# A four-layer hybrid block on one core: weights and rows loaded in another order, three norms and one shift on other engines, the last group stored in three pieces

## Chip, core and metric

The kernel runs on one core of one Trainium2 chip. The metric is the device time of one execution in microseconds (us), the median of several runs. All data is 32-bit floating point. The engines are TensorE (PE in the rows; its weight loads are PEld), VectorE (DVE), ScalarE (ACT), GpSimd (POOL) and SyncE (SP), which here only issues transfers.

## What is computed

The input x has 2 x 1024 rows of 128. Four residual layers follow one another, each on the layer-normalised rows (mean removed, divided by the deviation):

```python
x = x + attn_a(norm(x))   # linear attention, 16 heads of 8; q and k through elu + 1
x = x + ffn(norm(x))      # base product + bias, and LoRA experts: top 2 of 10 logits, 8 of them real, rank 16
x = x + attn_b(norm(x))   # chunks of 128 rows: causal softmax inside a chunk, plus q @ (sum of k^T v of the chunks before), times a sigmoid gate, then Wo
x = x + ffn(norm(x))      # the same weights as the second layer
```

## The kernel before

**Tiles and groups.** The 2048 rows are 16 tiles of 128 rows, kept in SBUF as `xs`. Four tiles are a group; groups 0 and 1 are the first batch, 2 and 3 the second. Nearly every step works on one group, and is called by its name and group number, as `xT0:1`.

**Orders written out by hand.** Each engine runs its own list of stages in order: `PE_TEXT` (L42), `ACT_ORDER` (L57), `DVE_ORDER` (L65), `POOL_ORDER` (L75). A number behind @ in `PE_TEXT` is the PSUM bank that the stage fills. Engines wait for one another by semaphores that count stages, so a stage late in one list holds back all that stands behind it there. TensorE also waits, before it fills a bank, until the last stage in it has been read (`take`, L624).

**Loading.** SP issues the rows (L267 to L271): group 0 as two halves of two tiles, groups 1 to 3 as one transfer each, then the biases. ScalarE issues the weights (L369 to L372): w_lin, w_qk, w_vgo, w_ffn. Meanwhile TensorE runs 16 idle products on a tile of ones (L659), and only then w_lin (L663), w_qk (L675) and the rest of the weight stages, which remove the mean from the weights.

**First layer.** VectorE makes the statistics of every tile (L480, L484), GpSimd turns the variance into the inverse deviation (L289, L290), ScalarE multiplies the rows by it into `xn` (norm0h for the halves of group 0, L395; norm0 for groups 1 to 3, L400), TensorE transposes (xT0h, xT0), and then come k, q, their feature maps (ScalarE L382, L383, VectorE L489), the sums over rows (kx), and lin_out.

**Middle.** The second layer has z, choose, args, exps, pick, weigh, hT, base, lora. The third begins with stats2 (VectorE, then GpSimd) and norm2. Its shift `nshift` = 0.125 - mean x inverse deviation is made on VectorE by two instructions on 128 x 4 elements (L551, L553), and ScalarE applies scale and shift (L405). Then come gram, u, scores, softmax, gate, val, att_out; GpSimd adds up the gram matrices (L306) and the bias to the rows (L296).

**End.** The fourth layer repeats the second. ffn_out1 (VectorE, L498) finishes groups 0 to 2; group 3 is finished in two halves, base_last and lora_last on TensorE and last on VectorE (L587). SP stores each as soon as VectorE is through (L272 to L276). Of the four tiles of group 3, each half of two is one store.

Of the kernel before, what the change touches and what calls it, by code (L numbers as in the profile page):

```python
# [863 lines left out]
```

## Time and profile before

| what | value |
|---|---|
| median of 3 runs | 114.67 us (114.35 to 114.77) |
| the profiled execution's own time | 114.27 us |
| its span, first to last instruction | 112.5 us |
| TensorE busy | 105.7 us, 94% of the span |
| VectorE, ScalarE, GpSimd busy | 71%, 55%, 48% |
| mean granted TensorE clock | 0.998 of full speed |

Times in the rows are us from the start of the span. Matmuls overlap in the pipeline, and their busy time counts the overlap once as busy without telling how full the engine is. A 32-bit product of 128 x 128 has two records in the trace, a transpose one. "[1.32 <-DMA xs<-in_x]" behind a row is the idle time of the engine before it and what ended that.

### The profile page before, as it was taken

The numbers are of one execution on the slowest core, as the hardware profiler recorded it, in microseconds if no ns is written. First come the engines' busy times: TensorE is split into PE (matmuls) and PEld (weight loads), VectorE is DVE, ScalarE is ACT, GpSimd is POOL, SyncE is SP. The second block draws the span as 40 slices with busy tenths as digits, with TensorE's granted clock in tenths as the row PEclk, the third lists the DMA queues.
The fourth block names the chain that finished last, engine by engine and source line by source line (L and its number), as shares of the span: only waits on it lengthen the run. The fifth ranks groups of instructions, "written<-read, shape, count | busy, mean of one in ns | idle before, by whom it ended". The sixth has DMA issues, their size and how long they took to land.

```text
span 112.5 us, 2357 instructions
## 1 busy us (share of the span) xinstructions
PE 105.7 (94%) x740; PEld 89.5 (80%) x740; DVE 80.2 (71%) x371; ACT 62.1 (55%) x164; POOL 54.0 (48%) x102
## 2 busy tenths in 40 slices
PE   6998999999999899979999999999999999999980
PEld 6996778897998799963867699883788858999970
DVE  0249514586998999999738989589708278968991
ACT  0419999986333622467995494986492530252220
POOL 6656950000896049778808406983042620796000
PEclk9999999999999999999999999999999999999999
DMA  2896000000000000000000000000000000000054
GB/s 49 209 404 251 0 0 0 6 3 0 0 3 0 6 0 0 6 0 6 0 0 0 0 6 0 0 0 0 0 0 0 9 0 0 0 0 0 0 213 165
DMA packets 2171, 3.75 MB, mean 33 GB/s; under 512 B 240, under 2 KB 880, under 8 KB 2160
## 3 DMA queue, kind: packets, MB, share of 16 engines
q1 hardware_dynamic: 1584, 2.49, 6.6%
q10 hardware_dynamic: 576, 1.12, 2.8%
q8 instruction: 6, 0.10, 0.3%
q14 instruction: 5, 0.04, 0.1%
HBM read 2.56 MB, written 1.05 MB: 32 GB/s over the span
## 4 chain that ended last, share of the span: by engine, by line
PE 54%; issue 14%; DVE 12%; POOL 10%; DMA 6%; SPq 1%; DVEq 0%; POOLq 0%
PE ps L636 13%; PE ps L632 9%; PE ps L641 6%; PE ps L773 6%; DMA xs<-in_x 6%; POOL rstd L290 4%; PE ps L747 4%; PE ps L814 3%; PE ps L828 3%; PE ps L827 3%; DVE st L480 3%; PE ps L808 3%; POOL xs_bias L296 3%; PE ps L760 2%; DVE xs L498 2%
## 5 line engine op out<-in xcount | busy, mean ns | idle before, releaser
L296 POOL TENSOR_TENSOR xs_bias<-xs,bias_all 128x512 f32<-128x512 f32 x12 | 15.6, 1305 | 28.0 <-DVE xs L494 18.6
L480 DVE BATCH_NORM_STATS2 st<-xs 128x6 f32<-128x128 f32 x64 | 13.9, 279 | 5.8 <-DMA xs<-in_x 5.5
L290 POOL TENSOR_TENSOR rstd<-rstd,half_neg 128x4 f32<-128x4 f32 (+1 forms) x17 | 17.0, 1002 | 1.4
L378 ACT ACTIVATE xT<-ps 128x512 f32<-128x512 f32 x15 | 8.9, 600 | 14.0 <-PE ps L632 14.0
L498 DVE SCALAR_TENSOR_TENSOR xs<-ps,rstd,xs_bias 128x128 f32<-128x128 f32 x32 | 8.8, 345 | 1.3 <-PE ps L773 1.1
L306 POOL TENSOR_TENSOR gram<-gram,gram_in 128x128 f32<-128x128 f32 x12 | 5.5, 456 | 8.8 <-ACT gram_in L378 8.0
L747 PE MATMUL ps<-wf,xT 128*128 128x138 f32 x64 | 8.9, 285 | 0.0
L747 PEld LDWEIGHTS ps<-wf,xT 128*128 128x128 f32 x64 | 8.1, 190 | 0.6 <-issue 0.5
L636 PE MATMUL ps<-k,w_vg 128*128 128x512 f32 x16 | 8.0, 602 | 0.0
L636 PE MATMUL ps<-xT,w_vg 128*128 128x512 f32 x16 | 8.0, 600 | 0.0
L378 ACT ACTIVATE ke<-ps 128x512 f32<-128x512 f32 x8 | 4.7, 597 | 5.9 <-PE ps L632 5.9
L611 DVE SCALAR_TENSOR_TENSOR gated<-gate,ps 128x512 f32<-128x512 f32 x8 | 5.5, 684 | 2.9 <-ACT gate L454 2.2
L773 PE MATMUL ps<-wf_in,ke 128*128 128x128 f32 x56 | 7.4, 278 | 0.1
L773 PEld LDWEIGHTS ps<-wf_in,ke 128*128 128x128 f32 x56 | 6.9, 192 | 0.8 <-issue 0.8
L405 ACT ACTIVATE xn<-xs,nshift,rstd 128x128 f32<-128x128 f32 x16 | 6.6, 487 | 1.4 <-DVE nshift L553 1.4
L660 PE MATMUL ps<-idle_rows 128*128 128x128 f32 x32 | 6.3, 386 | 1.1 <-DVE idle_rows L525 1.1
L760 PE MATMUL ps<-wf,xT 128*128 128x128 f32 x56 | 7.1, 276 | 0.0
L660 PEld LDWEIGHTS ps<-idle_rows 128*128 128x128 f32 x32 | 6.1, 298 | 1.1 <-DVE idle_rows L525 1.1
L760 PEld LDWEIGHTS ps<-wf,xT 128*128 128x128 f32 x56 | 6.7, 192 | 0.0
L459 ACT ACTIVATE pr<-pr,nmax 128x128 f32<-128x128 f32 x16 | 6.2, 394 | 0.3 <-DVE nmax L600 0.3
L489 DVE SCALAR_TENSOR_TENSOR k<-ke,k 128x512 f32<-128x512 f32 x4 | 2.9, 724 | 4.7 <-ACT ke L383 4.7
L828 PE MATMUL ps<-vgo_in,gated 128*128 128x128 f32 x32 | 6.2, 275 | 0.0
(132 smaller groups left out, 262.3 us busy)
## 6 DMA issues: line engine op xcount, KB each, us to landing
xs<-in_x SPq DMA_DIRECT2D x3, 256.0 KB, 7.2
out<-xs SPq DMA_DIRECT2D x3, 256.0 KB, 2.7
vgo_in<-in_w_vgo ACTq DMA_DIRECT2D x1, 384.0 KB, 6.9
bias_all<-in_bias SPq DMA_DIRECT2D x1, 384.0 KB, 7.8
qk_in<-in_w_qk ACTq DMA_DIRECT2D x1, 258.0 KB, 5.5
wa_in<-in_w_lin ACTq DMA_DIRECT2D x1, 256.0 KB, 3.6
xs<-in_x SPq DMA_DIRECT2D x2, 128.0 KB, 4.2
out<-xs SPq DMA_DIRECT2D x2, 128.0 KB, 2.2
```

The source lines that it names most:

```text
L290: return pool.tensor_tensor(rstd[:, n, t], rstd[:, n, t], half_neg[:, 0:t.stop - t.start], ALU.pow)
L296: pool.tensor_tensor(xs_bias[:, group(g), :], xs[:, group(g), :], added.unsqueeze(1).broadcast_to([P, TG, P]), ALU.add).then_inc(bias_adde ...
L378: act.activation(dst, tiles_of(kind, n) if src is None else src, ACT.Copy).then_inc(emptied[kind], 1)
L480: dve.bn_stats(st[:, n, i, :], xs[:, i, :]).then_inc(tile_stats, 1)
L498: return dve.scalar_tensor_tensor(xs[:, i, :], product, rstd[:, n, i:i + 1], xs_bias[:, i, :], ALU.mult, ALU.add)
L632: last = pe.transpose(dst[:, P * t:P * t + P], src(TG * g + t), ident[:, :])
L636: pe.matmul(take(kind, n), lhs, rhs, start=True, stop=True).then_inc(filled[kind], 1)
L660: pe.matmul(ps[:, BANKS - 1, 0:P], idle_rows[:, :], idle_rows[:, :], start=True, stop=True)
L747: last = pe.matmul(z_and_logits(f, n)[:, t, 0:ZW], xT[:, TG * n + t, :], wf[:, 0:ZW], start=True, stop=True)
L760: pe.matmul(dst[:, P * t:P * t + P], xT[:, TG * n + t, :], base_w, start=t == 0, stop=False)
L773: last = pe.matmul(bank(f"base{f}", n)[:, P * t:P * t + P], hT[:, TG * n + t, :], lora_b, start=False, stop=t == TG - 1)
L828: last = pe.matmul(cols, gated[:, 1, i, :], w_out[:, 1, :], start=False, stop=True)
```

## The change

Group 0 is loaded in one transfer; w_vgo moves from ScalarE's queue to SP's, behind groups 0 and 1; the biases move from SP's queue to the end of ScalarE's; w_qk is loaded and multiplied before w_lin. The 16 idle products become 8 ahead of w_qk and 3 behind it. norm0 of groups 1 to 3 runs on VectorE, as one tensor_scalar per tile (norm0h stays on ScalarE). The shift of the second norm runs on GpSimd behind stats2, as a product and a tensor_scalar on 128 x 4. Group 3 ends in pieces of 2, 1 and 1 tiles, each with its own TensorE, VectorE and store step. All four orders and the banks are new. What is left out below only renames semaphores, adds `last_piece`, and lets lora_last and base_last loop over a piece's tiles.

```diff
@@ -16,6 +16,7 @@
 LAST = GROUPS - 1
+PIECES = (2, 1, 1)
 H = 16
@@ -29,7 +30,7 @@
 BANKS = 8
-IDLE_PRODUCTS = 16
+IDLE_PRODUCTS = {0: 8, 1: 3}
@@ -40,44 +41,44 @@
 PE_TEXT = """
-w_lin:0@0 w_qk:0@1 xT0h:0@2 xT0h:1@3 w_m:0@4 k:0@5 w_ffn:0@6 xT0:1@7 w_vg:0@0 q:0@2 k:1@1 q:1@3 kx:0@5 xT0:2@6
-xT0:3@7 kx:1 k:3@0 k:2@1 q:2@3 kxT:0@7 den:0@6 den:1@5 kvT:0@4 kx:2@2 kvo:0@0 rden:0@1 q:3@7 rden:1@6
-lin_out:0@3 lin_out:1@4 xT1:0@5 kx:3 xT1:1@0 z0:0@6 z0:1@3 den:2@1 base0:0@5 den:3@2 kxT:1@0 base0:1@1 kvT:1@0
-hT0:0@2 rden:2@6 kvo:1@7 lora0:0 hT0:1@0 rden:3@2 lin_out:2@3 lin_out:3@4 xT1:2@7 lora0:1 z0:2@5 xT1:3@0
-base0:2@2 z0:3@3 base0:3@7 xT2:0@1 gram:0@0 u:0@1 gate:1@0 gate:0@1 scores:0@0 hT0:2@5 xT2:1@6 cross:0@1
-gram:1@0 gate:3@5 gate:2@6 lora0:2 pT:0@5 u:1@0 wT:0 scores:1@6 val:0@5 hT0:3@2 val:1@0 cross:1@1 lora0:3
-att_out:0@3 xT2:2@4 pT:1@6 gram:2@2 u:2@5 xT3:0@0 wT:1 scores:2@7 z1:0@3 xT2:3@6 val:2@2 cross:2@5 val:3@0 u:3@1
-gate:7@7 scores:3@2 gate:6@6 pT:2@0 gram:3@1 gate:4@3 wT:2 att_out:1@4 cross:3@7 val:5@2 xT3:1@6 pT:3@0 gate:5@1
-z1:1@3 wT:3 val:4@5 val:6@6 val:7@0 att_out:2@1 att_out:3@2 xT3:2@7 hT1:1@5 hT1:0@6 xT3:3@0 z1:2@3 z1:3@1
-base1:2@7 base1:0@5 base1:1@6 lora1:1 hT1:2@0 lora1:0 lora1:2 hT1:3@3 base_last:1@4 base_last:0@1 lora_last:0
-lora_last:1
+idle:0 w_qk:0@0 idle:1 w_lin:0@1 xT0h:0@2 w_m:0@3 w_ffn:0@4 w_vg:0@5 xT0h:1@6 xT0:1@7 k:0@0 k:1@1 q:1@2 q:0@3
+xT0:2@4 kx:0@6 xT0:3@7 k:2@0 kx:1 k:3@5 kxT:0@1 den:1@2 den:0@4 kvT:0@3 q:2@7 q:3@0 rden:0@6 kvo:0@1 rden:1@5
+kx:2@2 lin_out:0@4 kx:3 lin_out:1@3 kxT:1@7 xT1:0@1 kvT:1@6 xT1:1@0 z0:0@4 den:2@2 z0:1@0 kvo:1@7 den:3@3
+base0:0@6 rden:2@2 base0:1@7 rden:3@3 hT0:0@4 lin_out:2@5 lora0:0 hT0:1@2 xT1:2@4 lin_out:3@0 z0:2@1 base0:2@5
+xT1:3@3 lora0:1 base0:3@6 z0:3@3 xT2:0@0 gram:0@7 gate:1@0 u:0@7 gate:0@0 scores:0@1 hT0:2@2 gram:1@7 xT2:1@0
+lora0:2 gate:2@2 u:1@1 gate:3@7 scores:1@0 pT:0@5 cross:0@2 hT0:3@1 wT:0 cross:1@7 xT2:2@3 gram:2@4 lora0:3
+val:1@5 u:2@0 gate:5@1 pT:1@2 scores:2@4 cross:2@3 wT:1 gate:4@6 val:0@5 xT2:3@0 gram:3@1 att_out:0@2 gate:7@4
+val:2@6 u:3@7 xT3:0@5 val:3@0 scores:3@1 z1:0@6 cross:3@2 pT:2@4 att_out:1@5 wT:2 pT:3@0 gate:6@1 val:4@4
+xT3:1@6 wT:3 z1:1@0 val:7@7 val:6@3 val:5@5 hT1:0@4 att_out:3@6 att_out:2@2 xT3:3@7 hT1:1@3 xT3:2@5 z1:3@0
+z1:2@6 base1:2@4 base1:1@2 lora1:1 base1:0@3 lora1:0 hT1:3@5 hT1:2@0 base_last:0@1 lora_last:0 lora1:2
+base_last:1@6 lora_last:1 base_last:2@7 lora_last:2
 """
 PE_ORDER = stages(" ".join(item.split("@")[0] for item in PE_TEXT.split()))
 BANK = {PE_ORDER[at]: int(item.split("@")[1]) for at, item in enumerate(PE_TEXT.split()) if "@" in item}
 ACT_ORDER = stages("""
-w_lin:0 norm0h:0 norm0h:1 xT0h:0 xT0h:1 norm0:1 k:0 w_ffn:0 xT0:1 norm0:2 norm0:3 k:1 q:1 xT0:3 xT0:2 kx:0 w_m:0
-q:0 k:3 k:2 kxT:0 den:0 q:2 den:1 widen:0 kvo:0 widen:1 q:3 xT1:0 kx:1 xT1:1 z0:0 z0:1 den:2 exps0:0 kxT:1 den:3
-exps0:1 widen:2 hT0:0 kvo:1 widen:3 hT0:1 xT1:2 z0:2 xT1:3 norm2:0 z0:3 xT2:0 gram:0 exps0:2 u:0 gate:1 norm2:1
-gate:0 hT0:2 xT2:1 softmax:0 gate:3 gram:1 gate:2 exps0:3 pT:0 u:1 wT:0 hT0:3 softmax:1 norm2:2 xT2:2 pT:1
-gram:2 u:2 xT3:0 norm2:3 wT:1 z1:0 softmax:2 xT2:3 exps1:0 u:3 gate:7 gate:6 pT:2 gram:3 softmax:3 gate:4 wT:2
-xT3:1 pT:3 gate:5 z1:1 wT:3 exps1:1 xT3:2 hT1:1 hT1:0 xT3:3 z1:2 z1:3 exps1:2 exps1:3 hT1:2 hT1:3
+norm0h:0 w_lin:0 xT0h:0 w_m:0 norm0h:1 w_ffn:0 xT0h:1 xT0:1 k:0 k:1 q:1 xT0:2 q:0 xT0:3 k:2 kx:0 kxT:0 k:3 den:1
+den:0 widen:1 widen:0 q:2 kvo:0 q:3 kx:1 kxT:1 xT1:0 xT1:1 z0:0 den:2 z0:1 kvo:1 widen:2 exps0:0 den:3 widen:3
+exps0:1 hT0:0 hT0:1 xT1:2 z0:2 xT1:3 norm2:0 exps0:2 z0:3 xT2:0 gram:0 gate:1 u:0 norm2:1 gate:0 hT0:2 gram:1
+xT2:1 exps0:3 softmax:0 gate:2 u:1 gate:3 pT:0 norm2:2 hT0:3 softmax:1 wT:0 gram:2 xT2:2 u:2 gate:5 pT:1 norm2:3
+gate:4 wT:1 xT2:3 gram:3 softmax:2 gate:7 u:3 xT3:0 z1:0 softmax:3 pT:2 exps1:0 wT:2 pT:3 gate:6 xT3:1 wT:3 z1:1
+exps1:1 hT1:0 xT3:3 hT1:1 xT3:2 z1:3 z1:2 exps1:3 exps1:2 hT1:3 hT1:2
 """)
 DVE_ORDER = stages("""
-stats0h:0 stats0h:1 stats0:1 w_qk:0 stats0:2 stats0:3 k_feature:0 w_vg:0 k_feature:1 q_feature:1 kxT:0
-q_feature:0 k_feature:3 k_feature:2 den:0 kvT:0 den:1 q_feature:2 rden:0 rden:1 lin_out:0 q_feature:3 lin_out:1
-stats1:0 kxT:1 stats1:1 choose0:0 choose0:1 den:2 weigh0:0 kvT:1 weigh0:1 den:3 rden:2 ffn_out0:0 rden:3
-lin_out:2 stats2:0 lin_out:3 ffn_out0:1 norm2:0 stats1:2 choose0:2 stats2:1 stats1:3 choose0:3 norm2:1 weigh0:2
-scores:0 probs:0 ffn_out0:2 stats2:2 weigh0:3 scores:1 val:0 val:1 norm2:2 probs:1 ffn_out0:3 stats2:3 att_out:0
-stats3:0 norm2:3 scores:2 choose1:0 val:2 probs:2 val:3 weigh1:0 scores:3 probs:3 att_out:1 stats3:1 val:5
-choose1:1 val:4 val:6 val:7 weigh1:1 att_out:2 stats3:2 att_out:3 stats3:3 choose1:2 choose1:3 weigh1:2 weigh1:3
-ffn_out1:1 ffn_out1:0 ffn_out1:2 last:0 last:1
+stats0h:0 stats0h:1 w_qk:0 stats0:1 norm0:1 stats0:2 stats0:3 w_vg:0 norm0:2 k_feature:0 norm0:3 q_feature:1
+k_feature:1 q_feature:0 kxT:0 k_feature:2 den:1 den:0 kvT:0 k_feature:3 rden:0 q_feature:2 rden:1 q_feature:3
+lin_out:0 stats1:0 lin_out:1 stats1:1 kxT:1 kvT:1 choose0:0 den:2 choose0:1 den:3 weigh0:0 rden:2 weigh0:1
+lin_out:2 rden:3 ffn_out0:0 stats2:0 lin_out:3 stats1:2 choose0:2 ffn_out0:1 stats2:1 choose0:3 weigh0:2
+stats1:3 scores:0 ffn_out0:2 stats2:2 probs:0 weigh0:3 scores:1 probs:1 ffn_out0:3 val:1 stats2:3 scores:2 val:0
+att_out:0 stats3:0 val:2 probs:2 val:3 scores:3 choose1:0 probs:3 weigh1:0 att_out:1 stats3:1 val:4 choose1:1
+val:7 val:6 val:5 weigh1:1 att_out:3 stats3:3 att_out:2 stats3:2 choose1:3 choose1:2 weigh1:3 weigh1:2
+ffn_out1:0 ffn_out1:1 last:0 ffn_out1:2 last:1 last:2
 """)
 POOL_ORDER = stages("""
-pads:0 heads:0 stats0h:0 stats0h:1 ones:0 stats0:1 w_out:0 stats0:2 w_lora:0 stats0:3 causal:0 bias1:0 bias1:1
-stats1:0 stats1:1 args0:0 pick0:0 args0:1 pick0:1 bias2:0 bias1:2 stats2:0 bias1:3 bias2:1 stats1:2 args0:2
-stats2:1 pick0:2 grams:0 stats1:3 args0:3 grams:1 pick0:3 bias2:2 stats2:2 bias2:3 stats2:3 grams:2 stats3:0
-bias3:0 args1:0 pick1:0 grams:3 bias3:1 stats3:1 args1:1 pick1:1 bias3:2 stats3:2 bias3:3 stats3:3 args1:2
-pick1:2 args1:3 pick1:3
+heads:0 pads:0 stats0h:0 stats0h:1 ones:0 stats0:1 causal:0 w_lora:0 w_out:0 stats0:2 stats0:3 bias1:0 stats1:0
+bias1:1 stats1:1 args0:0 pick0:0 args0:1 pick0:1 bias1:2 bias2:0 stats2:0 norm2:0 stats1:2 args0:2 bias1:3
+pick0:2 stats2:1 norm2:1 bias2:1 stats1:3 args0:3 grams:0 bias2:2 pick0:3 stats2:2 norm2:2 grams:1 grams:2
+bias2:3 stats2:3 norm2:3 grams:3 bias3:0 stats3:0 args1:0 pick1:0 bias3:1 stats3:1 args1:1 pick1:1 bias3:3
+stats3:3 bias3:2 stats3:2 args1:3 pick1:3 args1:2 pick1:2
 """)
@@ -264,17 +269,17 @@
         def _(sp):
-            for h in range(2):
-                sp.dma_start(xs[:, half(h), :], x[:, half(h), :]).then_inc(x_in[h], 16)
-            for g in range(1, GROUPS):
-                sp.dma_start(xs[:, group(g), :], x[:, group(g), :]).then_inc(x_in[g + 1], 16)
-            sp.dma_start(bias_all[:, :], bias.partition_broadcast(P)).then_inc(bias_loaded, 16)
+            for g in range(2):
+                sp.dma_start(xs[:, group(g), :], x[:, group(g), :]).then_inc(x_in[g], 16)
+            sp.dma_start(vgo_in[:, :], w_vgo).then_inc(vgo_loaded, 16)
+            for g in range(2, GROUPS):
+                sp.dma_start(xs[:, group(g), :], x[:, group(g), :]).then_inc(x_in[g], 16)
             for stage, n in DVE_ORDER:
                 if stage in ("ffn_out1", "last"):
-                    t = group(n) if stage == "ffn_out1" else slice(TG * LAST + 2 * n, TG * LAST + 2 * n + 2)
+                    t = group(n) if stage == "ffn_out1" else last_piece(n)
                     sp.wait_ge(emptied[stage], DVE_NTH[stage, n])
                     sp.dma_start(out[:, t, :], xs[:, t, :]).then_inc(stored, 16)
-            sp.wait_ge(stored, 16 * (GROUPS + 1))
+            sp.wait_ge(stored, 16 * (GROUPS - 1 + len(PIECES)))
@@ -355,6 +360,12 @@
                     inverse_deviation(int(stage[5]), group(n)).then_inc(rstd_made[int(stage[5])], 1)
+                elif stage == "norm2":
+                    t = group(n)
+                    pool.wait_ge(rstd_made[2], POOL_NTH["stats2", n])
+                    settled(pool.tensor_tensor(nshift[:, t], mv[:, 2, t, 0], rstd[:, 2, t], ALU.mult))
+                    pool.tensor_scalar(nshift[:, t], nshift[:, t], -1.0, SHIFT, ALU.mult,
+                                       ALU.add).then_inc(nshift_made, 1)
                 elif stage in ("args0", "args1"):
@@ -366,10 +377,10 @@
         def _(act):
+            act.dma_start(qk_in[:, :], w_qk_in).then_inc(qk_loaded, 16)
             act.dma_start(wa_in[:, :], w_lin).then_inc(wa_loaded, 16)
-            act.dma_start(qk_in[:, :], w_qk_in).then_inc(qk_loaded, 16)
-            act.dma_start(vgo_in[:, :], w_vgo).then_inc(vgo_loaded, 16)
             act.dma_start(wf_in[:, :], w_ffn).then_inc(wf_loaded, 16)
+            act.dma_start(bias_all[:, :], bias.partition_broadcast(P)).then_inc(bias_loaded, 16)
             act.wait_ge(idle_rows_set, 1)
@@ -394,13 +405,8 @@
                     last.then_inc(half_normed, 1)
-                elif stage == "norm0":
-                    act.wait_ge(rstd_made[0], POOL_NTH["stats0", n])
-                    for i in range(TG * n, TG * n + TG):
-                        last = act.activation(xn[:, i, 0:P], xs[:, i, :], ACT.Copy, scale=rstd[:, 0, i:i + 1])
-                    last.then_inc(normed[0], 1)
                 elif stage == "norm2":
-                    act.wait_ge(nshift_made, DVE_NTH["norm2", n])
+                    act.wait_ge(nshift_made, POOL_NTH["norm2", n])
                     for i in range(TG * n, TG * n + TG):
@@ -545,12 +551,11 @@
                                              bank("w_vg", 0), ALU.mult, ALU.add).then_inc(emptied["w_vg"], 1)
-                elif stage == "norm2":
-                    t = group(n)
-                    dve.wait_ge(rstd_made[2], POOL_NTH["stats2", n])
-                    settled(dve.scalar_tensor_tensor(nshift[:, t], mv[:, 2, t, 0], -1.0, rstd[:, 2, t],
-                                                     ALU.mult, ALU.mult))
-                    dve.tensor_scalar(nshift[:, t], nshift[:, t], SHIFT, None, ALU.add).then_inc(nshift_made, 1)
+                elif stage == "norm0":
+                    dve.wait_ge(rstd_made[0], POOL_NTH["stats0", n])
+                    for i in range(TG * n, TG * n + TG):
+                        last = dve.tensor_scalar(xn[:, i, 0:P], xs[:, i, :], rstd[:, 0, i:i + 1], None, ALU.mult)
+                    last.then_inc(normed[0], 1)
                 elif stage == "q_feature":
@@ -587,8 +592,8 @@
                     dve.wait_ge(bias_added[3], POOL_NTH["bias3", LAST])
-                    for t in range(2):
-                        last = residual_scaled(3, TG * LAST + 2 * n + t, tiles_of("base_last", n)[:, t, :])
+                    for t in range(PIECES[n]):
+                        last = residual_scaled(3, last_piece(n).start + t, tiles_of("base_last", n)[:, t, :])
                     last.then_inc(emptied["last"], 1)
@@ -656,11 +661,13 @@
             pe.wait_ge(idle_rows_set, 1)
-            for _ in range(IDLE_PRODUCTS):
-                pe.matmul(ps[:, BANKS - 1, 0:P], idle_rows[:, :], idle_rows[:, :], start=True, stop=True)
-            pe.wait_ge(centre_made, 1)
             for stage, n in PE_ORDER:
-                if stage == "w_lin":
+                if stage == "idle":
+                    for _ in range(IDLE_PRODUCTS[n]):
+                        pe.matmul(ps[:, BANKS - 1, 0:P], idle_rows[:, :], idle_rows[:, :], start=True, stop=True)
+                    if n == 0:
+                        pe.wait_ge(centre_made, 1)
+                elif stage == "w_lin":
                     pe.wait_ge(wa_loaded, 16)
```

## Rows read from the trace of the kernel before

**Rows 1.** By stretch: length, busy PE, PEld, DVE, ACT, POOL; clock, DMA share, GB/s.
```profile
0.00:7.20 7.20, 6.09 (x32) 6.09 (x33) 1.57 (x9) 1.49 (x2) 4.38 (x16) 1.00 0.63 188
7.20:13.44 6.24, 5.80 (x37) 4.32 (x36) 4.26 (x26) 5.17 (x15) 4.68 (x9) 1.00 0.50 194
13.44:30.49 17.05, 16.84 (x126) 14.53 (x125) 10.44 (x22) 13.75 (x35) 3.82 (x7) 1.00 0.00 1
30.49:54.45 23.96, 22.20 (x170) 19.41 (x168) 22.58 (x130) 11.85 (x31) 16.82 (x30) 1.00 0.01 2
54.45:109.00 54.55, 54.52 (x382) 45.09 (x382) 40.44 (x185) 29.82 (x84) 24.34 (x44) 1.00 0.02 8
```

**Rows 2.** The chain that ended last, in order of time: start, length, what.
```profile
44.96 0.95 DVE nshift L551
...
45.93 1.20 DVE nshift L553
...
54.45 1.06 PE ps L632 x8
...
58.61 0.89 PE ps L773 x8
59.50 0.44 PE ps L632 x4
59.93 0.86 PE ps L636 x2
...
73.33 0.94 PE ps L747 x8
```

**Rows 3.** The idle products by line: shortest, median, longest ns, first and last start.
```profile
L660 PE MATMUL ps<-idle_rows x32: 274/421/580, 1.1 to 7.1; 128*128 128x128 f32 x32
```

**Rows 4.** DMA issues of the weights: count, KB, median us from issue to landing.
```profile
vgo_in<-in_w_vgo ACTq DMA_DIRECT2D x1, 384.0 KB, 6.9
...
qk_in<-in_w_qk ACTq DMA_DIRECT2D x1, 258.0 KB, 5.5
wa_in<-in_w_lin ACTq DMA_DIRECT2D x1, 256.0 KB, 3.6
```

**Rows 5.** Timeline, first issues and the second half's statistics: start, length, instruction.
```profile
0.79 0.41 ACTq L369 DMA_DIRECT2D wa_in<-in_w_lin  x1
...
1.23 0.46 ACTq L370 DMA_DIRECT2D qk_in<-in_w_qk  x1
...
6.20 0.49 DVE L480 BATCH_NORM_STATS2 st<-xs 128x6 f32<-128x128 f32 x2 [1.32 <-DMA xs<-in_x]
```

**Rows 6.** Timeline, steps of a group's norm; a four-tile VectorE tensor_scalar.
```profile
8.01 0.87 DVE L480 BATCH_NORM_STATS2 st<-xs 128x6 f32<-128x128 f32 x4 [1.10 <-DMA xs<-in_x]
...
8.79 0.36 DVE L484 BATCH_NORM_AGGREGATE mv<-st 128x2 f32<-128x6 f32 x4
...
9.24 0.24 POOL L289 TENSOR_SCALAR rstd<-mv 128x4 f32<-128x4 f32 x1 [1.14 <-DVE mv L484]
9.56 1.04 POOL L290 TENSOR_TENSOR rstd<-rstd,half_neg 128x4 f32<-128x4 f32 x1
...
10.64 1.28 ACT L400 ACTIVATE xn<-xs,rstd 128x128 f32<-128x128 f32 x4
...
57.97 0.88 DVE L606 TENSOR_SCALAR pr<-pr,rsum 128x128 f32<-128x128 f32 x4
```

**Rows 7.** Timeline, VectorE's shift of the second norm without and beside GpSimd.
```profile
65.81 0.17 DVE L553 TENSOR_SCALAR nshift<-nshift 128x4 f32<-128x4 f32 x1
...
71.38 1.53 POOL L306 TENSOR_TENSOR gram<-gram,gram_in 128x128 f32<-128x128 f32 x3
71.41 0.46 DVE L553 TENSOR_SCALAR nshift<-nshift 128x4 f32<-128x4 f32 x1
```

**Rows 8.** Timeline, GpSimd after its dense stretch.
```profile
58.84 1.52 POOL L306 TENSOR_TENSOR gram<-gram,gram_in 128x128 f32<-128x128 f32 x3 [2.97 <-ACT gram_in L378]
```

**Rows 9.** Timeline, VectorE's last instructions.
```profile
108.82 1.12 DVE L498 SCALAR_TENSOR_TENSOR xs<-ps,rstd,xs_bias 128x128 f32<-128x128 f32 x4 [0.24 <-PE ps L780]
```

More of the change, by code:

```diff
@@ L202, in hybrid_block @@
         emptied = {stage: sem(f"emptied_{stage}") for stage in dict.fromkeys(reader(*fill)[0] for fill in BANK)}
-        x_in = [sem(f"x_in{g}") for g in range(GROUPS + 1)]
+        x_in = [sem(f"x_in{g}") for g in range(GROUPS)]
         wa_loaded = sem("wa_loaded")
@@ L258, in group, with last_piece @@
             return slice(TG * g, TG * g + TG)
+        def last_piece(n):
+            first = TG * LAST + sum(PIECES[:n])
+            return slice(first, first + PIECES[n])
         def half(h):
@@ L527, in _ @@
                 if stage == "stats0h":
-                    dve.wait_ge(x_in[n], 16)
+                    dve.wait_ge(x_in[0], 16)
                     stats(0, half(n)).then_inc(half_stats_made, 1)
                 elif stage == "stats0":
-                    dve.wait_ge(x_in[n + 1], 16)
+                    dve.wait_ge(x_in[n], 16)
                     stats(0, group(n)).then_inc(stats_made[0], 1)
@@ L648, in normed_rows @@
                 else:
-                    pe.wait_ge(normed[n], ACT_NTH[f"norm{n}", g])
+                    pe.wait_ge(normed[n], (ACT_NTH if n == 2 else DVE_NTH)[f"norm{n}", g])
             def first_rows_transposed(g):
@@ L764, in _ @@
                     dst = take("base_last", n)
-                    for t in range(2):
-                        pe.matmul(dst[:, P * t:P * t + P], xT[:, TG * LAST + 2 * n + t, :], base_w, start=t == 0,
+                    for t in range(PIECES[n]):
+                        pe.matmul(dst[:, P * t:P * t + P], xT[:, last_piece(n).start + t, :], base_w, start=t == 0,
                                   stop=False)
@@ L778, in _ @@
                     pe.wait_ge(emptied["hT1"], ACT_NTH["hT1", LAST])
-                    for t in range(2):
-                        last = pe.matmul(bank("base_last", n)[:, P * t:P * t + P], hT[:, TG * LAST + 2 * n + t, :],
-                                         lora_b, start=False, stop=t == 1)
+                    for t in range(PIECES[n]):
+                        last = pe.matmul(bank("base_last", n)[:, P * t:P * t + P], hT[:, last_piece(n).start + t, :],
+                                         lora_b, start=False, stop=t == PIECES[n] - 1)
                     last.then_inc(filled["lora_last"], 1)
```

## The prediction

> **What bounds the kernel now.** I read the busy shares first: TensorE 94%. That figure counts pipelined products over each other, so I asked which stretch is bound by what. The table by stretch [rows 1] shows TensorE without a hole from 54.45 on, and VectorE busy for 22.58 of 23.96 us between 30.49 and 54.45: there VectorE is the limit, while GpSimd has 7 us free. The chain of waits [rows 2] agrees: it passes two tiny VectorE instructions at 45 us, and from 54.45 is TensorE alone.
>
> Next I priced TensorE's real work, since only holes and the ends can be won. Steady pieces of the chain cost 0.89 us for a stage of four products, 0.44 for four transposes, 0.86 for one 512-wide product, 0.94 for a z stage [rows 2]; a half transpose or a single product is a share of these. Counting stages in the written order:
> - 7.2 to 13.44: w_lin 0.64, w_qk 0.89, two half transposes 0.44, w_m 0.45, k 0.89, w_ffn 0.45, xT0 0.44, w_vg 0.86 = 5.1 of 6.2 us; hole 1.1.
> - 13.44 to 30.49: 11 product stages 9.8, 4 wide 3.4, 6 transposes 2.6, kxT, kvT, kvo 0.6 = 16.4 of 17.05; hole 0.6.
> - 30.49 to 54.45: 12 product stages 10.7, 4 z 3.8, 7 transposes 3.1, 3 wide 2.6, singles 0.5 = 20.7 of 24.0; hole 3.3.
> - 54.45 to 109: 31 product stages 27.6, 17 transposes 7.5, 17 wide 14.6, 4 z 3.8 = 53.5 of 54.55; hole 1.0.
>
> The change takes no counted product away, so it can win about 6 us of holes plus what it starts before 7.2; the last stretch has almost nothing to give.
>
> **The start.** Sixteen idle products are 32 records in 6 us (31 steps of 0.19) [rows 3], and w_lin follows them at 7.2 though its 256 KB, issued at 0.79, landed 3.6 later, at 4.4 [rows 4, 5]. Eight end near 1.1 + 16 x 0.21 = 4.5. Group 0 is now one transfer. Bounds of its landing: 4.4, as w_lin's 256 KB, first on its queue; and 6.2, where the second half ended VectorE's wait [rows 5]. I take 5.1, because 512 KB now stand first on the two queues instead of 384. The w_qk weights, first on ScalarE's queue, are taken the same, against 1.23 + 5.5 = 6.7 before [rows 4, 5]. Hand schedule from there:
> - w_qk 5.1 to 6.8 at the idle products' slow step, three idle products to 7.5, w_lin to 8.1 (its transfer second now, bounds 4.4 and 6.7).
> - VectorE: statistics of the two halves to 6.5 (half of 1.15 each, and a little), w_qk to 7.5, group 1 to 8.65 [rows 6]. Its GpSimd step takes 9.24 to 10.60 = 1.36 [rows 6], so the deviation is there at 10.1. norm0:1 now stands on VectorE directly behind stats0:1, so VectorE waits 1.4 us, and stats0:2, stats0:3 and w_vg queue behind that. ScalarE is relieved of three times 1.28 us; VectorE gets 12 x 0.22 = 2.6 [rows 6].
> - ScalarE: first norm at 7.0, w_lin copied 8.1 to 8.5, xT0h:0, w_m, then norm0h:1 near 9.1 to 9.75. TensorE: xT0h:0, w_m, w_ffn, w_vg to 10.0, xT0h:1 to 10.2, a hole to 11.05 (norm0:1 ends at 11.0), xT0:1 to 11.5, k:0 to 12.4. The weights for w_vg, moved behind two 256 KB pieces on SP, were issued behind those at 1.23 + 0.46 and landed 6.9 later, at 8.6 [rows 4, 5]; up to about 10 they cost nothing, since xT0:1 waits until 11.05 anyway. Bias and the last rows are first used past 12.
>
> By 12.4 TensorE has done what it had done at 13.44: ahead by 1.0. norm0:2 can start at 13.9, xT0:2 at 15.0, and TensorE stays filled to about 28, so some of the 0.6 hole goes too: I count 1.2 ahead.
>
> **The price on the other side: VectorE norms beside GpSimd.** At 71.41 a VectorE tensor_scalar of four elements took 0.46 where its like at 65.81 took 0.17. It ended as the first of three GpSimd instructions begun at 71.38 did (1.53 / 3 = 0.51) [rows 7]. The two at 45 us, 0.95 and 1.20 long in the chain, are the same wait [rows 2]. The new norms are that form, and GpSimd has a causal mask, two weight scalings and two deviations beside them. No row shows one beside the 1.04 us deviation step, so the cost runs from nothing to 0.5 behind norm0:1 plus 1.0 behind norm0:2. Alternating turns make half: 0.6. First stage: 1.2 - 0.6 = 0.6 won, bounds 1.35 won and 0.3 lost.
>
> The Trainium skill, page SBUF — State Buffer, section "SBUF: two separate sides", says that the port pair shared by VectorE and GpSimd is an exclusive lock for the whole instruction. By it the full 1.5 would be paid and the stage loses 0.3; the rows at 71 us agree for a GpSimd addition, none shows it for a power.
>
> **The second norm's shift.** VectorE loses eight tiny instructions, of which the two slow ones are 0.95 + 1.20 = 2.15 us of a stretch where it is 94% busy [rows 1, 2]. GpSimd gets two each time, priced by the 0.24 step [rows 6] with 0.1 between: 0.6 each, 2.4 in all. The first group's shift, begun at 44.96 and ready at 47.13 [rows 2], takes 0.7 instead of 2.2. All that was queued behind (stats2:1, choose, weigh, then hT0:2) moves up. TensorE cannot win more than its 3.3 of holes, and the ksum wait and the first hT0 are still there; the new order puts den:2 ahead of z0:1, which exposes ksum. I take 1.6, half of the hole and three quarters of the 2.15. Bounds: nothing, if GpSimd is the next late one, and 2.8, all of VectorE's relief in this stretch. Cover for GpSimd's 2.4: its idle 2.97 us before 58.84 [rows 8]; without it each group is 0.6 later.
>
> **The tail.** The last VectorE block of four takes 1.12 us [rows 9]. In the new order lora1:2 stands behind lora_last:0, so after TensorE's last product VectorE still owes about half of ffn_out1:2 (four tiles, 1.1) and two single tiles: about 1.05 us against 0.96 now. One store more, the last half as large; each store is issued after the other. I take 0.1 lost (bounds 0.3 won, 0.3 lost). Orders in the last stretch: 0, with 1.0 of holes as the most to win; as much to lose if one stage comes late.
>
> **Sum.** Span -0.6 - 1.6 + 0.1 = -2.1. The profiled execution took 114.27 (its span 112.5), 0.40 under the median of 114.67 but inside the spread. So 114.27 - 2.1 = 112.2 us.
>
> **Rivals.**
> 1. More is won: first stage without port waits (1.2), middle 2.75. 114.27 - 1.2 - 2.75 + 0.1 = 110.4. For it: VectorE's 94%; against: the exposed ksum.
> 2. Full port waits in the first stage: 114.27 + 0.3 - 1.6 + 0.1 = 113.1. For it: the rows at 71 us. The lock rule named above gives this one.
> 3. The early products stay slow. The granted clock reads 1.00 from the start [rows 1], but the idle products run at 421 ns, then 274 [rows 3], as 1.2 and 2.4 GHz would give; the median is the slow value, so the quick ones came late in that unbroken run from 1.1. Now TensorE stands still from 4.5 to 5.1. If the slow pace lasts to 10 us, k:0 ends at 13.4: the first stage wins nothing, 114.27 - 1.6 + 0.1 = 112.8, with the port waits 113.4.
> 4. **Slower:** GpSimd becomes the bound of the middle. If its queue has no 0.6 us free ahead of each second norm between 44 and 70 us, each of four groups comes 0.6 later and the VectorE relief is not turned into time: 114.27 - 0.6 + 2.4 + 0.1 = 116.2. It decides once GpSimd is continuously busy from bias1:2 to grams:2. Against it: 3 us idle before 58.84. A part that does nothing at all is possible for the fewer idle products: the row transfer, not they, would then set the start (within rival 3's number).
>
> **Chances.** Forecast 0.40, rival 1 0.20, rival 2 0.16, rival 3 0.11, rival 4 0.13. A difference of 0.5%, 0.57 us, is about what can be told here: under 114.1 is faster, over 115.2 slower. Forecast and rival 1 are faster; rivals 2 and 3 mostly, with a quarter to a third of each inside the half per cent; rival 4 is slower mostly. Faster 0.78, same 0.10, slower 0.12. The range 109.9 to 114.9 goes past rival 1 by half of the last stretch's hole and past rival 3, and leaves out rival 4 and little else.
>
> **What would show it.** Right: w_qk before 5.6, k:0 ending near 12.4, VectorE idle about 1.4 us before the first norm, no VectorE instruction over 0.3 us for the shift, VectorE's share of the middle stretch down, hT0:2, the transposes at 54.45 in the chain [rows 2], near 52.5, the end of TensorE 2 us earlier. Wrong: TensorE waiting for norm0:2 past 15.5, four-tile norms over 1.5 us, TensorE waits on gram sums or on ScalarE's second norm behind a GpSimd without idle time, or holes of over 2 us after 54.

## The result and the profile after

The changed kernel takes 112.84 us, median of 4 runs (112.17, 112.34, 113.34, 113.46), against 114.69 of the kernel before: ratio 0.9843, 95% interval 0.9805 to 0.988. The forecast was 112.2, range 109.9 to 114.9. The profiled execution took 112.17 (span 110.4) against 114.27 (112.5): 2.1 less, as the sum said. The median is 0.6 higher because the runs of this kernel fall into two groups, near 112.25 and near 113.4; the profile below is of the first, and what the second does differently is shown with the experiments.

The page's first part says little by itself: TensorE has 93% instead of 94%, GpSimd 50% instead of 48%.

```profile
span 110.4 us, 2339 instructions
PE 102.9 (93%) x730; PEld 87.5 (79%) x730; DVE 79.1 (72%) x375; ACT 58.7 (53%) x152; POOL 55.3 (50%) x110
```

The table by stretch of the changed kernel, columns as in [rows 1]. The cuts are the start of w_qk, the end of k:0, the first z0, hT0:2 and TensorE's last product.

```profile
0.00:5.97 5.97, 3.56 (x17) 3.40 (x17) 0.45 (x3) 1.49 (x2) 3.22 (x13) 1.00 0.60 171
5.97:12.85 6.88, 6.09 (x40) 4.76 (x41) 5.15 (x32) 3.59 (x10) 5.37 (x12) 1.00 0.58 224
12.85:29.96 17.11, 17.11 (x130) 14.87 (x130) 13.45 (x43) 12.53 (x28) 4.57 (x7) 1.00 0.01 1
29.96:51.72 21.76, 21.28 (x166) 19.11 (x165) 19.48 (x118) 10.98 (x29) 15.34 (x29) 1.00 0.01 3
51.72:106.62 54.90, 54.90 (x384) 45.35 (x382) 39.79 (x182) 30.11 (x85) 26.83 (x52) 1.00 0.03 9
```

Against [rows 1]: k:0 ends at 12.85 instead of 13.44 (0.59 won). hT0:2 begins at 51.72 instead of 54.45 [rows 2], 2.73 earlier, so the middle won 2.14 more. VectorE, busy for 22.58 of 23.96 us there before, has 2.3 us free now. From hT0:2 to the end of TensorE's last product it is 54.90 us; before it was 54.79 (54.45 to 109.24, where the last record there, begun at 108.96, ends). From that product to the end of the span it is 3.78 instead of 3.26: the tail lost 0.52. Together -0.59 - 2.14 + 0.11 + 0.52 = -2.1.

The timeline of the changed kernel at the places that the prediction named:

```profile
5.68 0.49 DVE L486 BATCH_NORM_STATS2 st<-xs 128x6 f32<-128x128 f32 x2 [4.63 <-DMA xs<-in_x]
5.97 1.13 PE L686 MATMUL ps<-centre,qk_in 128*128 128x128 f32 x8 [1.30 <-DMA qk_in<-in_w_qk]
...
10.45 0.99 DVE L557 TENSOR_SCALAR xn<-xs,rstd 128x128 f32<-128x128 f32 x4 [1.49 <-POOL rstd L295]
11.50 0.66 PE L637 MATMUL ps<-ident,xn 128*128 128x128 f32 x4 [0.79 <-DVE xn L557]
...
14.03 0.87 DVE L557 TENSOR_SCALAR xn<-xs,rstd 128x128 f32<-128x128 f32 x4
14.29 1.12 POOL L295 TENSOR_TENSOR rstd<-rstd,half_neg 128x4 f32<-128x4 f32 x1
...
30.26 1.27 POOL L301 TENSOR_TENSOR xs_bias<-xs,bias_all 128x512 f32<-128x512 f32 x1
30.50 1.06 DVE L566 TENSOR_SCALAR ksum<-same_head,kx 128x16 f32<-128x16 f32 x1
31.61 1.07 PE L646 MATMUL ps<-ksum,qT 128*128 128x16 f32 x8 [0.48 <-DVE ksum L566]
...
43.93 0.20 POOL L366 TENSOR_TENSOR nshift<-mv,rstd 128x4 f32<-128x4 f32 x1
44.22 0.20 POOL L367 TENSOR_SCALAR nshift<-nshift 128x4 f32<-128x4 f32 x1
...
46.64 0.60 PE L637 MATMUL ps<-ident,xn 128*128 128x128 f32 x4
...
47.69 0.25 POOL L326 TENSOR_TENSOR picked<-ex 128x32 f32<-128x32 f32 x1
...
48.22 1.04 POOL L295 TENSOR_TENSOR rstd<-rstd,half_neg 128x4 f32<-128x4 f32 x1
...
48.85 0.19 DVE L523 TENSOR_TENSOR ew<-picked,den 128x32 f32<-128x32 f32 x1
...
51.72 0.60 PE L637 MATMUL ps<-ident,qe 128*128 128x128 f32 x4
...
106.23 0.39 PE L787 MATMUL ps<-wf_in,ke 128*128 128x128 f32 x2
107.06 0.34 DVE L504 SCALAR_TENSOR_TENSOR xs<-ps,rstd,xs_bias 128x128 f32<-128x128 f32 x1
107.77 0.44 SPq L281 DMA_DIRECT2D out<-xs  x1
```

How to read it. Rows and w_qk land together, at 5.7 and 5.8 rather than 5.1. VectorE waits 1.49 us before the first norm on its side. At 14.03 four norm tiles take 0.87 beside GpSimd's deviation step: no port wait. Nor does a VectorE product at 48.85 wait for the deviation step begun at 48.22. At 30.50 a VectorE step beside GpSimd's 512-wide addition is held until that ends (30.26 + 1.27 = 31.53), and TensorE waits 0.48 for it. The shift costs GpSimd two steps of 0.20.

A row from the timeline of the kernel before that was not used ahead of the prediction shows where TensorE stood still longest in the middle:

```profile
48.87 0.33 PE L632 MATMUL ps<-ident,xn 128*128 128x128 f32 x1 [0.81 <-ACT xn L405]
```

It is xT2:0 waiting for the second norm, and the norm for the shift. In the changed kernel xT2:0 runs at 46.64 without a wait, with the same stages behind it: 2.23 ahead, 0.81 of it this wait. So 2.23 - 0.81 = 1.42 had been won before any shift mattered.

### The profile page after: what moved, and what is told of

Its sections match the earlier page's. It is cut to its first block, busy times and chain, and to the rows that moved or that the text cites. A ratio compares the mean times of both kernels' runs of the same rounds, so it can differ in the third digit from the quotient of the medians.

```text
span 110.4 us, 2339 instructions
## 1 busy us (share of the span) xinstructions
PE 102.9 (93%) x730; PEld 87.5 (79%) x730; DVE 79.1 (72%) x375; ACT 58.7 (53%) x152; POOL 55.3 (50%) x110
## 3 DMA queue, kind: packets, MB, share of 16 engines
HBM read 2.56 MB, written 1.05 MB: 33 GB/s over the span
## 4 chain that ended last, share of the span: by engine, by line
PE 80%; DVE 10%; DMA 5%; POOL 1%; issue 1%; DVEq 0%
PE ps L641 19%; PE ps L646 14%; PE ps L637 12%; PE ps L754 6%; PE ps L780 6%; PE ps L767 6%; DMA qk_in<-in_w_qk 5%; PE ps L834 3%; PE ps L835 3%; PE ps L821 3%; PE ps L815 3%; DVE st L486 2%; PE ps L722 2%; DVE qT L577 1%; DVE xs L500 1%; DVE qT L495 1%
## 5 line engine op out<-in xcount | busy, mean ns | idle before, releaser
L834 PE MATMUL ps<-vgo_in,gated 128*128 128x128 f32 x32 | 6.3, 278 | 0.0
L835 PE MATMUL ps<-vgo_in,gated 128*128 128x128 f32 x32 | 6.2, 275 | 0.0
L490 DVE BATCH_NORM_AGGREGATE mv<-st 128x2 f32<-128x6 f32 x64 | 6.1, 156 | 0.0
L526 DVE TENSOR_TENSOR qe<-ps,ew 128x512 f32<-128x512 f32 x8 | 5.5, 691 | 0.3
```

The source lines that it names most:

```text
L834: pe.matmul(cols, gated[:, 0, i, :], w_out[:, 0, :], start=True, stop=False)
L835: last = pe.matmul(cols, gated[:, 1, i, :], w_out[:, 1, :], start=False, stop=True)
```

## The experiments

Times are medians, with the ratio to the kernel before on the same chip and its interval.

**1. The shift back on VectorE, all else changed.** The code of the kernel before stands on VectorE again; in GpSimd's list (first pair, the other three groups alike) and VectorE's:

```diff
-stats2:0 norm2:0 stats1:2
+stats2:0 stats1:2
...
-stats1:2 choose0:2 ffn_out0:1 stats2:1 choose0:3 weigh0:2
+stats1:2 norm2:0 choose0:2 ffn_out0:1 stats2:1 choose0:3 norm2:1 weigh0:2
...
-weigh0:3 scores:1
+weigh0:3 norm2:2 scores:1
...
-scores:2 val:0
+scores:2 norm2:3 val:0
```

> The changed kernel with the second norm's shift put back on VectorE, everything else as changed. If the shift is the largest part (VectorE was 94% busy in the middle and two of its four shifts waited about 2 us for GpSimd), the time rises by 1.0 to 2.0 us, to about 114, the first shift pair again takes over 1 us beside a GpSimd bias addition, and the transposes hT0:2 move from 51.7 to 52.7 or later. If the new orders did it, the time rises by less than 0.5.

114.66 (113.86 to 115.75, 10 runs), ratio 0.999 [0.9952, 1.0029]: 1.8 above the changed kernel, inside what was expected. By the profiled executions, both with w_qk quick (runs 5 to 8 show what that means), it is 1.9 (114.11 against 112.17). Its timeline:

```profile
46.77 0.60 PE L637 MATMUL ps<-ident,xn 128*128 128x128 f32 x4
...
49.17 1.27 POOL L301 TENSOR_TENSOR xs_bias<-xs,bias_all 128x512 f32<-128x512 f32 x1
49.23 1.23 DVE L551 SCALAR_TENSOR_TENSOR nshift<-mv,rstd 128x4 f32<-128x4 f32 x1 [0.33 <-POOL rstd L295]
...
52.06 1.13 PE L646 MATMUL ps<-xT,qT 128*128 128x128 f32 x8 [0.94 <-DVE qe L520]
...
53.03 0.60 PE L637 MATMUL ps<-ident,qe 128*128 128x128 f32 x4
```

A step of four elements on each partition takes 1.23 us because a GpSimd addition began 0.06 us before it, and TensorE pays 0.94 for what was queued behind. It is the second group's shift; the first, which had been expected to be the slow one, takes 0.13 and 0.17 here. Up to xT2:0 nothing is lost: it begins at 46.77 without a wait, 0.13 behind the changed kernel. hT0:2, at 53.03, is 1.31 behind, and the rest of the 1.9 comes later. So the wait of 0.81 of the kernel before goes away under the new lists even with the shift on VectorE, and a later shift loses the time again.

**2. The shift on GpSimd, all else as before.** In GpSimd's list norm2 stands directly behind each stats2, and it goes out of VectorE's:

```diff
-bias1:2 stats2:0 bias1:3
+bias1:2 stats2:0 norm2:0 bias1:3
...
-stats2:1 pick0:2
+stats2:1 norm2:1 pick0:2
...
-ffn_out0:1 norm2:0 stats1:2
+ffn_out0:1 stats1:2
```

> The kernel before with only the shift moved to GpSimd behind stats2, its other orders kept. If the shift is worth 1.6 us by itself, 113.1 (1.0 to 2.0 won). If the old order has no use for VectorE's free time, or GpSimd is late with its gram sums and bias additions, 114.2 to 114.7.

113.92 (113.68 to 114.38, 10 runs), ratio 0.9936 [0.991, 0.9961]: only 0.75 won, between the two expectations. The timeline shows where GpSimd is late:

```profile
51.78 0.25 POOL L321 TENSOR_TENSOR picked<-ex 128x32 f32<-128x32 f32 x1
...
52.06 0.19 DVE L521 TENSOR_REDUCE den<-picked 128x4 f32<-128x36 f32 x1 [1.46 <-POOL picked L321]
...
53.72 0.63 PE L632 MATMUL ps<-ident,qe 128*128 128x128 f32 x4 [0.34 <-DVE qe L526]
```

VectorE, relieved of the shift, comes to weigh0:2 by 50.6 and waits 1.46 us for pick0:2, which stands behind stats2:1 and norm2:1 in GpSimd's list. This is rival 4 in one place: GpSimd is the late one. In the changed kernel pick0:2 stands ahead of stats2:1 and is done at 47.69 + 0.25. Alone the shift wins 0.75; all else without the shift wins nothing (run 1); together they win 1.8. So each needs the other. That the place of pick0:2 is the reason is read from the trace, where TensorE's own wait behind it is 0.34, and no run moved it by itself.

**3. norm0 back on ScalarE, all else changed.** With the instructions of before; VectorE's list and ScalarE's:

```diff
-w_qk:0 stats0:1 norm0:1 stats0:2 stats0:3 w_vg:0 norm0:2 k_feature:0 norm0:3 q_feature:1
+w_qk:0 stats0:1 stats0:2 stats0:3 w_vg:0 k_feature:0 q_feature:1
...
-w_ffn:0 xT0h:1 xT0:1 k:0 k:1 q:1
+w_ffn:0 xT0h:1 norm0:1 xT0:1 k:0 norm0:2 norm0:3 k:1 q:1
```

> The changed kernel with norm0 of groups 1 to 3 back on ScalarE. If the VectorE norms pay for themselves (ScalarE is the later engine between 9 and 20 us, VectorE's wait of 1.5 us is covered), the time rises by 0.5 to 1.5 us and TensorE's transposes xT0:1 and xT0:2 come later. If they only move work, within 0.3 us. If VectorE's wait is harmful, 0.3 to 0.8 us faster.

115.32 (114.68 to 117.11, 10 runs), ratio 1.0044 [1.0008, 1.0079]. By the profiled executions, again both with w_qk quick, it is 2.5 above the changed kernel (114.68 against 112.17), more than the 0.5 to 1.5 expected.

```profile
12.24 0.65 PE L637 MATMUL ps<-ident,xn 128*128 128x128 f32 x4 [1.64 <-ACT xn L411]
...
14.80 2.44 ACT L411 ACTIVATE xn<-xs,rstd 128x128 f32<-128x128 f32 x8
...
19.72 1.16 PE L646 MATMUL ps<-wa,xT 128*128 128x128 f32 x8 [1.49 <-ACT xT L389]
...
32.54 1.18 PE L754 MATMUL ps<-wf,xT 128*128 128x138 f32 x8
```

Eight tiles hold ScalarE for 2.44 us at 14.80, with the copies for k:1 and q behind them, and the first z0 begins at 32.54 instead of 29.96. So the new start depends on the three norms being on VectorE. The 2.5 is what it costs to take them out of lists written for them, not what they won by themselves, and other places for them in ScalarE's list were not tried.

**4. Two pieces instead of three at the end.**

```diff
-PIECES = (2, 1, 1)
+PIECES = (2, 2)
```

> The changed kernel with the last group in two pieces of two tiles. The last store of the changed kernel was issued 0.3 us after VectorE had finished because two other issues of 0.43 us stood in front of it, and the end stands 3.95 us behind TensorE's last product instead of 3.5. If the third store costs that, 0.3 to 0.4 us faster, about 112.4. If the smaller last store pays for its issue, 0 to 0.3 us slower.

112.84 (112.02 to 113.43, 6 runs), ratio 0.9821 [0.9774, 0.9868]; the lowest is 0.15 under the lowest of the changed kernel. Not the 0.3 expected. Its profiled execution has 3.7 us from TensorE's last product to the end (108.00 to 111.7), against 3.78 with three pieces in the profile above; but over the nine traces with three pieces this stretch runs from 3.6 to 3.9. What the size of the pieces is worth, if anything, is less than can be told here.

**5. to 8. The start of TensorE.** Four kernels on one chip: the changed kernel again, with 11 and with 3 idle products ahead of w_qk, and with den:2 moved. The second kernel's edit (the third has 3 in place of 11):

```diff
-IDLE_PRODUCTS = {0: 8, 1: 3}
+IDLE_PRODUCTS = {0: 11, 1: 3}
```

and the fourth's, in TensorE's list, with ScalarE's list likewise:

```diff
-z0:0@4 den:2@2 z0:1@0 kvo:1@7
+z0:0@4 z0:1@0 den:2@2 kvo:1@7
```

> The changed kernel itself once more, as the base for the three others of this set. 112.2 to 113.5; if its two groups of runs are real, some runs near 112.2 and some near 113.4, and none between.

> The changed kernel with 11 idle products ahead of w_qk instead of 8. They should end near 5.7, when w_qk lands, so that TensorE has no gap there. The four runs of the changed kernel fell in two groups, 112.2 to 112.3 and 113.3 to 113.5. If in the later group the early products stay at the slow pace after the gap from 4.5 to 6, all runs here fall near 112.2. If the two groups come from when the rows or the weights land, or from something later, they stay.

> The changed kernel with 3 idle products ahead of w_qk. They end near 2.4 and TensorE stands still for over 3 us. If idle products bring up the pace of the first weight products, w_qk and what follows run at the slow 0.21 us per record until 10 or later, and the time is 113.4 or more in every run. If they do nothing, 112.2 to 113.4 as with 8.

> The changed kernel with den:2 behind z0:1 again, on TensorE and ScalarE. In the changed kernel TensorE waited 0.48 us at 31 us for the key sums, whose VectorE instruction took 1.06 us beside a GpSimd bias addition. If TensorE's clock of work decides there, 0.3 to 0.5 us faster. If what follows (den:3, widen, lin_out:2) then comes later by as much, no difference, within 0.2.

| kernel | median (lowest to highest, runs) | ratio [95%] |
|---|---|---|
| changed, again | 113.51 (113.37 to 113.77, 6) | 0.9893 [0.9862, 0.9925] |
| 11 idle products | 112.28 (112.06 to 113.40, 6) | 0.9799 [0.976, 0.9838] |
| 3 idle products | 113.64 (112.98 to 114.24, 6) | 0.9908 [0.987, 0.9946] |
| den:2 behind z0:1 | 112.48 (111.66 to 113.01, 4) | 0.9797 [0.9747, 0.9847] |

On this chip all six runs of the same changed kernel belong to its upper group. The timeline of one:

```profile
1.11 3.78 PE L667 MATMUL ps<-idle_rows 128*128 128x128 f32 x16 [1.11 <-DVE idle_rows L531]
5.97 2.05 PE L686 MATMUL ps<-centre,qk_in 128*128 128x128 f32 x8 [1.09 <-DMA qk_in<-in_w_qk]
...
12.69 0.49 PE L637 MATMUL ps<-ident,xn 128*128 128x128 f32 x3
```

w_qk starts at the same 5.97 as in the profile above but takes 2.05 instead of 1.13, and xT0:1 comes 1.19 later. The same line by itself, shortest, median and longest ns and first and last start, in the changed kernel's first profile:

```profile
L686 PE MATMUL ps<-centre,qk_in x8: 275/275/348, 6.0 to 6.8; 128*128 128x128 f32 x8
```

and in this one:

```profile
L686 PE MATMUL ps<-centre,qk_in x8: 421/421/552, 6.0 to 7.6; 128*128 128x128 f32 x8
```

Seven steps in 0.8 us against seven in 1.6: half the pace, as 1.2 and 2.4 GHz would give, though the granted clock reads 1.00 in both. In both, TensorE did its 16 idle records in 3.6 to 3.8 us and then stood still for 1.1 to 1.3 us until w_qk landed. What differs ahead of the hole is the pace of the last idle products. Those of 4.3 to 4.7 us, first in the changed kernel's first profile, then in this one:

```profile
L667 PE MATMUL ps<-idle_rows x3: 275/298/401, 4.0 to 4.4; 128*128 128x128 f32 x3
...
L667 PE MATMUL ps<-idle_rows x3: 421/421/421, 4.0 to 4.5; 128*128 128x128 f32 x3
```

Six traces have 8 idle products. In two the last of them are already quick, and w_qk is quick (the first profile and run 1). In four all 16 records are slow: w_qk is slow in three (profiled at 113.57 here, 113.43 in run 4, 113.01 with den:2 moved) and quick in one (run 3). So the pace does not rise at the same moment in every execution, and whether it rises before the idle products end goes with w_qk's pace in five of the six. No run here shows what sets that moment.

With 11 idle products TensorE works through to the landing, and five of six runs are in the lower group; the sixth, 113.40, was not profiled. With 3, which leave 3.4 us still, the one profile is at the slow pace too, though two of the six runs (112.98 and 113.29) are under the 113.4 expected of all. With den:2 moved the four runs fall into the two groups again (111.66 and 112.04; 112.92 and 113.01), each 0.4 to 0.5 lower, as expected. The slow w_qk is rival 3, in a share of the runs.

**9. and 10. Both corrections together, with three and with two pieces.** Edits as above: 11 idle products, den:2 behind z0:1; the second also PIECES = (2, 2).

> The changed kernel with 11 idle products ahead of w_qk instead of 8 (three more), and with den:2 of the first layer behind z0:1 instead of ahead of it. Theory (two separate costs that add): 11 idle products carry TensorE to the landing of w_qk, so w_qk runs at about 1.1 us rather than 2.05 in nearly every run, and den:2 behind z0:1 hides the 512-wide addition of kx on which TensorE waited 0.48: lowest 111.7, median 111.9, no run of the main group near 113. Rival (the two gains share one hole, VectorE's in the middle): no better than 11 idle products alone, 112.3.

> As the kernel with 11 idle products and den:2 behind z0:1, and the last group in two pieces of two tiles instead of 2, 1, 1. Theory (the last store stands behind the issue of the one before it, 0.43 us, so three pieces cost what they save and more): 0.3 below the kernel with three pieces, median 111.6. Rival (the smaller last piece pays for its issue): the same as with three pieces within 0.1, or 0.2 above.

111.53 (111.44 to 111.80, 6 runs), ratio 0.9703 [0.9677, 0.973], and 111.88 (111.33 to 113.03, 6 runs), 0.9719 [0.9687, 0.9751]. The first beats both kernels, with no run in an upper group, and is 0.3 to 0.4 below what was expected; its timeline:

```profile
1.11 4.97 PE L667 MATMUL ps<-idle_rows 128*128 128x128 f32 x22 [1.11 <-DVE idle_rows L531]
6.00 1.13 PE L686 MATMUL ps<-centre,qk_in 128*128 128x128 f32 x8
...
32.08 0.96 PE L646 MATMUL ps<-ksum,qT 128*128 128x16 f32 x8
...
51.28 0.60 PE L637 MATMUL ps<-ident,qe 128*128 128x128 f32 x4
```

No hole ahead of w_qk, none ahead of den:2, and hT0:2 is 0.44 earlier: the ksum wait of 0.48 turned into time. The gains add. Two pieces gained nothing again, so the 0.3 that the theory of the queued last store had promised does not show. The 113.03 among its runs is the profiled one:

```profile
7.51 1.13 PE L686 MATMUL ps<-centre,qk_in 128*128 128x128 f32 x8 [1.34 <-DMA qk_in<-in_w_qk]
```

Here w_qk landed 6.6 us after its issue instead of 5.1 and then ran at the quick pace. A late landing is thus a second way to a run that is over 1 us longer, and 11 idle products do not cover it.

**11. The rows of group 0 in two transfers again, with 11 idle products.**

```diff
-            for g in range(2):
-                sp.dma_start(xs[:, group(g), :], x[:, group(g), :]).then_inc(x_in[g], 16)
+            for h in range(2):
+                sp.dma_start(xs[:, half(h), :], x[:, half(h), :]).then_inc(x_in[h], 16)
+            sp.dma_start(xs[:, group(1), :], x[:, group(1), :]).then_inc(x_in[2], 16)
```

> The changed kernel with 11 idle products and the rows of group 0 in two transfers of two tiles again, each half's statistics waiting for its own transfer. Theory (the landing of the rows sets the start: with halves the second one ended VectorE's wait at 6.20 before the change, with one transfer both halves started at 5.68): the second half's statistics near 6.2, norm0:1 0.3 to 0.5 later, and the time 0.3 to 0.5 above the kernel with 11 idle products alone, 112.6 to 112.8. Rival (the landing is hidden behind w_qk and the weight stages): 112.3, no difference.

112.44 (112.02 to 112.92, 6 runs), ratio 0.9775 [0.9742, 0.9809]; with one transfer it was 0.9799 [0.976, 0.9838]. That is between the theory and its rival, and no difference can be told from the medians. In the profiled run, the slowest of the six, the second half came late:

```profile
4.27 0.49 DVE L487 BATCH_NORM_STATS2 st<-xs 128x6 f32<-128x128 f32 x2 [3.22 <-DMA xs<-in_x]
5.68 1.06 PE L687 MATMUL ps<-centre,qk_in 128*128 128x128 f32 x8
...
7.11 0.49 DVE L487 BATCH_NORM_STATS2 st<-xs 128x6 f32<-128x128 f32 x2 [2.13 <-DMA xs<-in_x]
...
12.20 0.66 PE L638 MATMUL ps<-ident,xn 128*128 128x128 f32 x4 [0.49 <-DVE xn L558]
```

There xT0:1 begins 0.61 later than with one transfer (12.20 against 11.59) and hT0:2 as much (52.42 against 51.81), though w_qk landed 3.6 us after its issue instead of 5.0. So the late half did cost in this run; what the single transfer won over all runs is not shown.

**12. The kernel before with 9 idle products instead of 16.**

```diff
-IDLE_PRODUCTS = 16
+IDLE_PRODUCTS = 9
```

> The kernel before with 9 idle products instead of 16, nothing else. Theory (the row transfers and the norm set the start of the first transposes, the idle products only w_lin and w_qk): TensorE's w_lin starts near 5 instead of 7.2, the first transposes no more than 0.3 earlier, and the time within 0.4 of before, 114.3 to 114.9. Rival 1 (the idle products set the start): up to 1.0 less, 113.7. Rival 2 (TensorE stands still ahead of w_qk and its products then run at the slow pace): 0.5 to 1.0 more, 115.3.

114.86 (114.31 to 115.19, 12 runs), ratio 0.999 [0.9969, 1.0011]: the time is as the theory said.

```profile
4.77 0.88 PE L665 MATMUL ps<-wa_in,centre 128*128 128x384 f32 x2
6.75 1.16 PE L679 MATMUL ps<-centre,qk_in 128*128 128x128 f32 x8 [1.10 <-DMA qk_in<-in_w_qk]
```

w_lin starts 2.4 us earlier and nothing comes of it. The first half's transpose comes 1.45 earlier (7.75 against 9.20), where 0.3 at most was expected, but the first z0 does not (30.61 against 30.49). Fewer idle products are worth nothing by themselves in the old order. Here too TensorE stood still for 1.10 us ahead of w_qk, behind idle products and w_lin, and w_qk ran at the quick pace; the pace had risen before 4.3 us, inside the idle products. The end of this profile bears on the tail. From TensorE's last product to the end it takes 3.7 us (109.32 to 113.0), where the profile of the kernel before has 3.26 with the same last steps. The two last stores landed later (KB each and us from issue to landing; first the kernel before, then this run):

```profile
out<-xs SPq DMA_DIRECT2D x2, 128.0 KB, 2.2
...
108.19 1.13 PE L780 MATMUL ps<-wf_in,ke 128*128 128x128 f32 x8
...
out<-xs SPq DMA_DIRECT2D x2, 128.0 KB, 2.6
```

## Why the prediction was right, and where not

**The sum** was right (-2.1 in the profiled executions), two of its terms were not, and the median lies above it by a rival that came true in part of the runs. That the sum agrees to 0.1 is partly luck: the middle won 0.5 more than forecast, and the tail and the last stretch lost 0.5 more.

- **The start, 0.6.** Measured 0.59, by errors that happen to cancel. Landing: taken 5.1, measured 5.7 for the rows and 5.8 for w_qk, the upper half of the bounds. w_qk was taken from 5.1 to 6.8 at the slow step and ran from 5.97 to 7.10 at the quick one, which gave back most of that; k:0 ends at 12.85 instead of 12.4. **Port waits:** taken 0.6, measured about 0.1 (0.99 against 0.87 for the norm at 10.45, none at 14.03). The price came from a GpSimd addition [rows 7] and was carried over to a deviation step of four elements, which no row had shown; it does not hold VectorE. The Trainium skill, page SBUF — State Buffer, section "SBUF: two separate sides", has an exclusive lock for the whole instruction between GpSimd and a VectorE instruction in a two-port mode or with two SBUF inputs. The trace agrees for the 512-wide additions (1.06 and 1.23 us for VectorE steps begun beside them) and not for this step: four norm tiles ran beside it without a wait, and so did the VectorE product at 48.85, which has two SBUF inputs. So rival 2 fell.
- **The shift, 1.6.** Direction and mechanism were right, the size was not: the stretch won 2.14. Alone the shift gives 0.75, close to the 0.81 that TensorE waited at xT2:0 before. The orders, which the prediction counted at nothing in this stretch apart from den:2, gave more: the same stages were 1.42 ahead before xT2:0 (0.59 of that from the start), and run 1 keeps that lead with the shift on VectorE. From xT2:0 to hT0:2 it is another 0.5, which the runs do not divide between shift and orders. The prediction took VectorE's relief as one number (2.15 of two slow steps) and did not ask what stood next in GpSimd's list; in run 2 VectorE's next wait is for pick0:2.
- **den:2 ahead of z0:1** exposed ksum as said: 0.48 of wait, 0.44 in the time.
- **The tail, 0.1 lost.** Measured 0.52, past the bound of 0.3. VectorE's part was right (it ends 0.78 behind TensorE's last product, 0.70 before [rows 9]). The rest lies behind it: 3.0 us from VectorE's end to the end of the span, 2.56 before. The last store is issued 0.37 behind VectorE's end (107.77 against 107.40), since the issues of two others stand in front. But the 0.52 can't be put down to the change as it stands: in run 12, whose last steps and stores are those of the kernel before, the same stretch is 3.7 us. So the size of this term stays open.
- **The last stretch, 0.** Measured 0.1 lost.
- **Rival 1** came half true in the middle (2.14, between 1.6 and 2.75) and not in the first stage.
- **Rival 3**, at 0.11, gave 112.8. By their times it comes true in two of the first four runs and in all six of a later set, of which one was profiled, and costs 1.2 us there. The runs it takes are at 113.3 to 113.8 instead; that its number with port waits, 113.4, meets this is chance, since the port waits are not there and the start costs more than the whole first stage's gain. The prediction weighed this rival by a hole from 4.5 to 5.1; the hole is 1.1 to 1.3 us long. Its remark that fewer idle products might do nothing holds as well, in the old order: run 12.
- **Rival 4** did not occur in the changed kernel, and in run 2 only in one place, where the time still fell.
- Of the signs announced, VectorE's wait (1.49), the shift steps and hT0:2 (51.72; 52.5 announced) came; w_qk before 5.6 and k:0 near 12.4 did not.
